# Another order of ten items, and one engine instead of two for their step sizes, ahead of a Mamba scan

### What does this kernel compute?

```python
xz = x @ in_w.T
xi, z = jnp.split(xz, 2, axis=-1)                # z: the gate
...
xc = jax.nn.silu(xc)                             # after the convolution of xi
dbl = xc @ xproj_w.T
dt, Bm, Cm = (dbl[..., :r], dbl[..., r:r + n], dbl[..., r + n:])
delta = jax.nn.softplus(dt @ dt_w.T + dt_b)      # the step sizes
A = -jnp.exp(A_log)
dA = jnp.exp(delta[..., None] * A)
dBu = delta[..., None] * Bm[:, :, None, :] * xc[..., None]
def step(h, inp):
    da, dbu, c = inp
    h = da * h + dbu
    return (h, jnp.einsum('bdn,bn->bd', h, c))
...
y = ys.swapaxes(0, 1) + xc * D_skip
return y * jax.nn.silu(z) @ out_w.T              # both directions, batch 128, 5 tokens, 512 channels, 16 states
```

### Which lines change?

- `STEPS`: items 5 and 6 trade places, so that step 3 of direction 0 comes ahead of step 2 of direction 1.
- All ten `delta_` additions are on VectorE; before, GpSimd made items 2, 3, 4, 7, 8 and 9. GpSimd keeps the clearing of `drows`, which now stands at the head of its scan.
- The first two gate products and their copies out of PSUM come later in the lists of TensorE and ScalarE and use banks 6 and 7; the further ones and the parts of the softplus are ordered anew around them.
- On VectorE `u_` of the next item comes ahead of `lost`; items 7 and 8 are taken together, and 9 later.
- SyncE issues the load of row 1 of delta and the second load of u behind the sending of item 8.

```diff
-        STEPS = [(0, 0), (0, 1), (0, 2), (1, 0), (1, 1), (1, 2), (0, 3), (1, 3), (0, 4), (1, 4)]
+        STEPS = [(0, 0), (0, 1), (0, 2), (1, 0), (1, 1), (0, 3), (1, 2), (1, 3), (0, 4), (1, 4)]
...
-        BY_POOL = [(2, 3, 4), (7, 8, 9)]
...
-        Z_BANK = [4, 5, 6, 7, 4, 5, 6, 7]
+        Z_BANK = [6, 7, 6, 7, 4, 5, 6, 7]
@@ TensorE
             xt(0)
-            pe.wait_ge(rc_ready, 1)
-            z(0)
-            pe.wait_ge(rc_ready, 2)
-            z(1)
             pe.wait_ge(bct_ready, 2)
             pe.wait_ge(rc_ready, 3)
             xt(1)
-            pe.wait_ge(z_copied, NEZ + 2)
             dt_product(5)
             dt_product(6)
             pe.wait_ge(rc_ready, 5)
...
             pe.wait_ge(CT_ready, 1)
             spread_c(1)
-            xt(3)
+            pe.wait_ge(CT_ready, 2)
+            z(0)
             pe.wait_ge(rc_ready, 6)
             dt_product(7)
-            pe.wait_ge(CT_ready, 2)
-            z(2)
-            xt(4)
+            xt(3)
+            z(1)
             pe.wait_ge(rc_ready, 7)
             dt_product(8)
-            z(3)
-            xt(5)
+            xt(4)
+            pe.wait_ge(z_copied, NEZ + 1)
+            z(2)
             pe.wait_ge(rc_ready, 8)
             dt_product(9)
+            xt(5)
+            pe.wait_ge(z_copied, NEZ + 2)
+            z(3)
             pe.wait_ge(rc_ready, 9)
             z(4)
             xt(6)
@@ ScalarE
             b_middle(1)
-            silu_z(0, ACT.Copy)
-            logarithm(2)
-            logarithm(3)
-            silu_z(1, ACT.Copy)
-            logarithm(4)
+            for n in range(2, 5):
+                logarithm(n)
             high(0)
+            softplus_terms(5)
             copy_cd(0)
-            softplus_terms(5)
             middle(0)
+            softplus_terms(6)
             high(1)
-            softplus_terms(6)
             middle(1)
             copy_cd(1)
+            softplus_terms(7)
             high(2)
-            softplus_terms(7)
             middle(2)
+            silu_z(0, ACT.Copy)
+            softplus_terms(8)
             high(3)
-            softplus_terms(8)
             middle(3)
+            silu_z(1, ACT.Copy)
             softplus_terms(9)
...
             high(5)
             silu_z(2)
+            silu_z(3)
             middle(5)
+            silu_z(4)
             high(6)
-            silu_z(3)
+            silu_z(5)
             middle(6)
-            silu_z(4)
             high(7)
-            silu_z(5)
+            silu_z(6)
             middle(7)
-            silu_z(6)
+            high(8)
             silu_z(7)
             store(act, 7)
-            high(8)
             middle(8)
@@ GpSimd
-            def delta_(n):
...
-            for n in BY_POOL[0]:
-                delta_(n)
-            pool.wait_ge(xc_ready, 2 * DC)
-            pool.wait_ge(bc_ready, 2)
-            for q in range(2):
-                pool.memset(drows[0:KS // 2, q, :], 0.0).then_inc(cleared, 1)
-            for n in BY_POOL[1]:
-                delta_(n)
...
         def scan_gpsimd(pool):
+            pool.wait_ge(xc_ready, 2 * DC)
+            pool.wait_ge(bc_ready, 2)
+            for q in range(2):
+                pool.memset(drows[0:KS // 2, q, :], 0.0).then_inc(cleared, 1)
@@ VectorE
-            NEXT = {1: (5,), 2: (6,), 3: (7,), 4: (8, 9)}
+            NEXT = {1: (5,), 2: (6,), 3: (7, 8), 4: (9,)}
             delta_(0)
             u_(0)
             for n in range(NI):
                 more = NEXT.get(n, ())
-                for m in more[:1]:
-                    lost(m)
-                if n in (0, 5):
+                if n not in (4, NI - 1):
                     delta_(n + 1)
                 rest(n)
                 if n not in (4, NI - 1):
                     u_(n + 1)
+                for m in more[:1]:
+                    lost(m)
                 skip_(n)
                 for m in more[:1]:
                     above(m)
                 for m in more[1:]:
                     lost(m)
+                low(n)
+                for m in more[1:]:
                     above(m)
-                low(n)
@@ SyncE
             store(sp, 6)
-            sp.wait_ge(p_stored[2], stored(2, 7))
-            load_delta(sp, 0, 0, 1, 2, u_landed[0])
-            load_u(sp, 0, 0, 2, ST - 1)
             sp.wait_ge(early_landed, 16 * 4)
             send_last(sp, 8)
             sp.wait_ge(p_stored[0], stored(0, 7))
+            load_delta(sp, 0, 0, 1, 2, u_landed[0])
+            load_u(sp, 0, 0, 2, ST - 1)
             sp.wait_ge(p_stored[1], stored(1, 8))
             load_delta(sp, 0, 0, 2, 3, third_landed)
             send_last(sp, 9)
```

### What did one profiled run look like?

How to read it: one execution, slowest core, us unless ns; L and a number is a source line. 1 busy time by engine, 2 the same in 40 slices (tenths; PEclk the granted TensorE clock), 3 DMA queues, 4 the chain that set the end, 5 groups by cost and what they waited for, 6 DMA issues and landing times.

```text
span 489.7 us, 6898 instructions
## 1 busy us (share of the span) xinstructions
PE 442.6 (90%) x1817; PEld 219.6 (45%) x1817; DVE 373.1 (76%) x706; ACT 238.6 (49%) x422; POOL 173.7 (35%) x167
## 2 busy tenths in 40 slices
PE   8999999999999989899878658898888889799997
PEld 3555554555565447654454402222222222285654
DVE  0247496565766667687999988999999999988756
ACT  1053413221312232388797776888888888431100
POOL 5000100100000020204741326998989898331000
PEclk9899999999999999999989958999999999999999
DMA  7993009500000000050226655546654664520000
GB/s 202 338 310 112 1 11 315 177 1 0 0 2 0 0 0 1 1 162 0 83 81 194 180 146 168 161 136 200 181 160 137 205 180 138 166 64 12 11 12 21
DMA packets 36596, 52.28 MB, mean 107 GB/s; under 512 B 5952, under 2 KB 26956, under 8 KB 36572
## 3 DMA queue, kind: packets, MB, share of 16 engines
q1 hardware_dynamic: 35420, 50.79, 35.0%
q10 hardware_dynamic: 1152, 1.19, 0.8%
HBM read 35.08 MB, written 16.52 MB: 105 GB/s over the span
## 4 chain that ended last, share of the span: by engine, by line
PE 64%; DVE 12%; SPq 7%; issue 6%; DMA 6%; ACT 3%; POOL 1%; DVEq 0%; POOLq 0%; ACTq 0%
PE ps L327 14%; PE ps L399 12%; PE ps L2122 7%; PE ps L1770 4%; PE ps L2089 4%; PE ps L1031 3%; DMA brows<-bparts 3%; PE ps L1723 3%; DMA area<-in_xT 2%; PE ps L1736 2%; PE ps L1745 2%; PE ps L348 2%; SPq L1571 2%; DVE da L1944 2%; DVE rc L1411 2%
## 5 line engine op out<-in xcount | busy, mean ns | idle before, releaser
L1838 ACT ACTIVATE da<-da 128x512 f32<-128x512 f32 x128 | 79.0, 629 | 21.1 <-DVE da L1944 18.6
L1944 DVE TENSOR_TENSOR da<-ps,expA 128x512 f32<-128x512 f32 x128 | 83.9, 685 | 5.5 <-PE ps L1723 4.8
L1913 POOL TENSOR_TENSOR gb<-da,hb 128x512 f32<-128x512 f32 x62 | 77.8, 1276 | 27.3 <-ACT da L1838 22.4
L327 PE MATMUL ps<-area,convw 128*128 128x384 f32 (+1 forms) x220 | 75.1, 495 | 1.6 <-DMA area<-in_xT 1.6
L399 PE MATMUL ps<-wall,peT 128*128 128x512 f32 x144 | 67.8, 593 | 0.0
L1723 PE MATMUL ps<-drows,selb 96*128 96x512 bf16 x128 | 48.3, 400 | 10.3 <-DVE da L1944 6.2
L327 PEld LDWEIGHTS ps<-area,convw 128*128 128x128 f32 (+1 forms) x220 | 42.1, 194 | 30.2 <-issue 3.0
L587 ACT ACTIVATE kvs<-ps 128x512 f32<-128x512 f32 x36 | 21.5, 597 | 52.6 <-PE ps L399 52.6
L1736 PE MATMUL ps<-urows,brows 96*128 96x512 bf16 x96 | 35.3, 398 | 12.2 <-DVE gb L1951 7.3
L579 ACT ACTIVATE peT<-ps 128x384 f32<-128x384 f32 x24 | 11.8, 490 | 67.9 <-PE ps L327 61.4
L1723 PEld LDWEIGHTS ps<-drows,selb 96*128 96x128 bf16 x128 | 11.3, 97 | 59.3 <-DVE da L1944 49.9
(11 more groups left out here) (248 smaller groups left out, 761.8 us busy)
## 6 DMA issues: line engine op xcount, KB each, us to landing
area<-in_xT SPq DMA_DIRECT2D x11, 768.0 KB
yscr<-inw SPq DMA_DIRECT2D x28, 208.0 KB
brows<-bparts SPq DMA_DIRECT2D x16, 240.0 KB, 3.1
dparts<-pt SPq DMA_DIRECT2D x21, 128.0 KB, 2.4
drows<-dparts SPq DMA_DIRECT2D x14, 192.0 KB, 2.9
uparts<-pt SPq DMA_DIRECT2D x18, 128.0 KB, 2.4
urows<-uparts SPq DMA_DIRECT2D x15, 144.0 KB, 2.8
inw<-in_in_wT SPq DMA_DIRECT2D x2, 1024.0 KB, 8.0
```

Source lines behind the costliest of these rows:

```text
L327: mm = pe.matmul(bank(T_EMB + j % 2, 0, EN), convw[0:n, k, h * P:(h + 1) * P], xbuf[0:n, q, k, c * EN:(c + 1) * EN], start=(k == 0), stop= ...
L1838: act.activation(da_at(q, j), da_at(q, j), ACT.Exp, scale=-1.0).then_inc(da_ready, 1)
L1913: pool.tensor_tensor(gb_at(q, j), da_at(q, j), state, ALU.mult).then_inc({2: m2_done, 3: m3_done, 4: m4_done}[s_], 1)
L1944: dve.tensor_tensor(da_at(q, j), bank(j % 2), expA[:, j % 2, :], ALU.mult).then_inc(e_free, 1)
```

### How fast was the old version?

| | |
|---|---|
| time, median of 3 runs | 491.83 us (490.68 to 492.24) |
| profiled execution | 491.83 us, span 489.7 us |
| TensorE matmul busy | 442.6 us (90%) |
| VectorE busy | 373.1 us (76%) |
| ScalarE busy | 238.6 us (49%) |
| GpSimd busy | 173.7 us (35%) |
| mean granted clock of TensorE | 0.979 of full speed |
| chain that ended last | TensorE 64%, VectorE 12%, SyncE's queue 7%, issue 6%, DMA 6%, ScalarE 3%, GpSimd 1% |

### Did it help?

New time over old: 1.008, so slower.

The changed kernel took 495.38 us (median of 4 runs, 494.64 to 496.32), the kernel before 491.42 us on the same chip: ratio 1.008, 95% interval 1.0053 to 1.0106, so 2.6 to 5.2 us slower. The profiled execution has a span of 493.3 us against 489.7.

A forecast was written before the change was run, and what follows sets the result against it. The prediction took VectorE as the limit while the scan's operands are prepared: 0.7 us from additions, stretching and the store wait plus 1.3 us of new wait, about 2 us on 491.8, gives 493.8 us, 8 in 10 between 491.4 and 496.2.

The forecast's parts named there:

- the length of that wait: VectorE before the multiply that reads xt(3): stands about 1.3 us, as z(0) and a product go ahead on TensorE.
- The additions on VectorE: Preparation of the scan's operands: six additions add about 3.6 us; about 1.1 and 0.9 us return from less stretching.
- The wait for a store: VectorE at 284.42 us, at the last `low`: its wait of 0.88 us for a store goes.
- The loads: SyncE's u loads come 3 to 4 us later, the next group's about 2, of which the scan takes nearly all.
- The strongest way to the other side: Preparation: earlier softplus terms and the smaller sixth item free VectorE of waits; scan starts 2 us earlier, 489.8 us.

### Why the prediction came out as it did

The prediction said slower, 493.8 us within 491.4 to 496.2; it took 495.38, which is 3.96 us over the kernel before where about 2 were forecast. Direction and mechanism held, and one term was sized at less than half. It is in part luck that the time is so well inside the range: in the traced pair the preparation and the start of the scan alone lost 4.76 us, which added to 491.42 would be 496.2, the upper end.

**The main cause.** TensorE's list puts the gate product z(0), which must wait for ScalarE's second copy into CT, and the step-size product of item 7 ahead of the turning of `xc` for item 3 (xt(3)), for which VectorE, the limit of this stage, is waiting. VectorE stood 3.34 us before u_(3), the multiplication that reads it, and had stood not at all there before. In the kernel before, putting a gate product (z(2), with the same wait for CT) and that product ahead of xt(3), with nothing else changed, cost 1.03% (0.52 to 1.54): as much as the whole change, 0.8%. In the changed kernel, with each of the first three gate products put behind the xt that it had held up, 0.33% was left (0.13 to 0.54). So their place accounts for about 0.47 of the 0.8%, by an estimate from the two intervals for 0.1 to 0.8. In that kernel the product of item 7 still stood ahead of xt(3), waited 2.53 us for VectorE there, and VectorE stood 1.39 us before u_(3). As an estimate from its rows, xt(3) could have started 2.0 us earlier without that product, so by this estimate that wait too belongs to the order of the list; no run put the product back.

**The step that failed: the length of that wait.** It was put at 1.3 us, from z(0) at 1.88 us and a product at full speed; it measured 3.34 us. The copy into CT came when it was expected: it ended at 250.17 us, which is 252.5 on the clock of the kernel before. But from the start of z(0) to the end of xt(3) 5.9 us went by, not 4. z(0) took 2.74 us and the product 1.91 instead of 1.02, with a granted clock of 0.72 and 0.71 in the two stretches of 3 us, which is partly the lower of the two levels, 1.2 instead of 2.4 GHz. TensorE had waited 4.16 us ahead of xt(2), whose matmuls then ran at a granted clock of 0.58, and 1.90 us ahead of z(0). The Trainium skill, "TensorE: Matmul & The Clock Gate", section "What's actually happening", says that TensorE's clock gate is set by how busy the array has been recently; the traces agree: when the wait ahead of z(0) was 3.83 us, with TensorE at full clock until then, z(0) took 3.47 us, and with 4.04 us 3.78. The prediction took its durations from rows at full clock and did not ask what the new wait would do to it.

**The additions on VectorE: right.** Six at 0.6 us were to add 3.6 us, with some 2.0 given back because GpSimd no longer stretches VectorE's operations. VectorE's waits in the preparation rose from 1.50 us (0.26, 0.36 and 0.88) to 4.47, and the preparation from 55.81 to 60.38, so its own work rose by 4.57 - 2.97 = 1.6 us. In the changed kernel with the six additions back on GpSimd, VectorE's own work was 1.8 us less than in the trace of the changed kernel, but 1.2 us of that are one earlier addition that both have on VectorE; it took 1.92 us beside a GpSimd operation in the one and 0.69 us in the other. The row of 1.75 us before, a subtraction of 128x512 beside a running addition of GpSimd, has no like among the rows of that form after; they take 0.68. The Trainium skill, "GPSIMD Engine Reference", section "Specifications", says that GpSimd shares its SBUF interfaces with VectorE and that there is contention with instructions of VectorE that have two SBUF inputs; the trace agrees, since the stretched one has two, and VectorE's three operations beside GpSimd's addition at 250.07 us, each with an input in PSUM, took 0.68 to 0.74 us.

**But they are not what made it slow.** With the six additions back on GpSimd and the rest of the change kept, the kernel took 499.0 us, not less: VectorE then waited 7.50 us in the preparation instead of 4.47. In this order of work the additions are better off on VectorE. Of the 4.1 us by which that trace is longer, 2.2 arose in the preparation and the start of the scan and 2.0 in the rest, at a lower granted clock (0.90 against 0.97 from 300 to 350 us); why the clock was lower there stays open.

**The wait for a store: wrong in part.** VectorE's wait of 0.88 us for a store, before the last `low`, was to go; 0.62 stayed, as the wait for another store.

**The loads: right that little comes of them alone, by a way not foreseen in its size.** The scan's second u load for group 0 was issued 7.1 us later, not 3 to 4, and the first matmul that waits for it came 6.6 us later (at 290.11 us, which is 292.45 on the clock of the kernel before, against 285.85). The next group's first use came 4.76 us later, which is the delay of VectorE's last work, 4.57, and 0.19 more. With items and loads as before and the rest changed the start of the scan took 9.70 us against 9.81, and the kernel was not faster: 1.1% (0.72 to 1.49) over the kernel before, with three of six runs at the time of the changed kernel and three 3.5 us above it at a lower mean clock. The late load is hidden behind what group 1 waits for.

**The strongest way to the other side** was that ScalarE's earlier softplus terms would free VectorE of waits. The wait of 3.34 us before u_(3) alone refutes it: it was TensorE's xt(3) that came late.

**The sum of the profiled pair:** 4.57 + 0.19 in the preparation and the start of the scan, 1.2 in the rest, less 2.34 by which this execution came to the change sooner, is 3.6 us, the difference of the spans. The last two are not terms of the change that were shown: the rest ranged from 195.3 to 198.9 us over the kernels tried, and in the two executions of 198.9 (items and loads back, and additions back on GpSimd) the granted clock from 300 to 350 us was 0.90, against 1.00 before and 0.97 in the changed kernel. Whether the change itself lengthens the rest is open. No run gave the wait before u_(3) at full clock. By the rows, z(0) and the product together took 1.75 us longer than at full clock; and with items and loads back, where z(0) started at the same point but took 3.78 us instead of 2.74, xt(3) ended 0.87 us later.

### What carries over to other kernels?

Where one engine is the limit and another feeds it, look in the feeder's list for what stands ahead of each thing the limiting engine needs: work with a wait of its own, put ahead of it, passes its wait and its duration on, less the slack that there was, even if that work is small and not urgent. Put such work behind, one piece for each item and not two together: two together moved the wait to the next item (1.57 us). And cost it at the clock that the feeder will have after its new wait, not at the one of rows from a busy stretch.

### What was not expected of the hardware?

- A z of 1.88 us at full clock took 2.74 to 3.78 us right after a wait of 1.9 to 4.0 us of TensorE, in five kernels' traces (2.74, 2.76, 3.47, 3.78, 3.78). In a sixth a pair of z whose full-clock length is 3.60 us took 4.47; the wait there, of 2.51 us, lay ahead of the product and the xt before it.
- The same addition of 128x512 on VectorE, delta_(1), took 1.92 us in the traces where GpSimd worked on `cd` at that time and 0.68 or 0.69 us in the others, in kernels that don't differ from the changed one up to there in the lists of these two engines. That is 1.2 us between single traces that no edit made.
- Fourteen fp32 matmuls of 128 x 256, which the trace counts as 28, took 6.21 us at a granted clock of 1.00, 0.44 us each. All fourteen were meant to fit in a wait of 4.2 us.
